# In the scan of the second layer, every fourth step's products of state and C move to GpSimd

## The diff under test

In each step with n % 4 == 1 (`pooled`) GpSimd multiplies the state with C, whose row now also lies in DRAM (`b_rows` has 32 rows) and comes by a broadcasting DMA into `csp`. In such a step nothing is spread into `CB`, and the decay of k = 1 goes there. `state` has two buffers by n % 2. TensorE sums a pooled step's products just ahead of those of the step two later (`order`); that step's product on VectorE writes the same buffer of `read` and so waits for `summed`. The loops of VectorE and TensorE are written out instead of `Fori`. All 16 gathers are issued after the last drive, into the memory of `xnT`. Outside `state_scan`, `b_row` and its copy by ScalarE have 32 partitions instead of 16, and the DRAM tensor 32 rows.

```diff
@@ -1281,9 +1281,10 @@
     RING = 4
     wide = lambda bank: ps[:, bank:bank + 2, :].rearrange("p b n -> p (b n)")
     with s.ctx:
+        csp = s.sb("c_spread", [P, 2, T])
         bsp = s.sb("b_spread", [P, RING, T])
         drive = s.sb("drive", [P, 2, G, T])
-        state = s.sb("state", [P, G, T])
+        state = s.sb("state", [P, 2, G, T])
         read = s.sb("read", [P, 2, G, T])
         zero = s.sb("zero", [P, CH], BF16)
         skip = read[:, 0]
@@ -1291,6 +1292,8 @@
         wo = g.wscan
         zeroed = s.sem("ss_zeroed")
         bloaded = [s.sem(f"ss_b_loaded{e}") for e in range(RING)]
+        cloaded = [s.sem(f"ss_c_loaded{e}") for e in range(2)]
+        pool_read = s.sem("ss_read_by_pool")
         spread = s.sem("ss_c_spread")
         decayd = s.sem("ss_decay")
         drived = s.sem("ss_drive")
@@ -1301,58 +1304,79 @@
         gatedd = s.sem("ss_gated")
         outd = s.sem("ss_out")
         outc = s.sem("ss_out_copied")
-        back = s.sb("back", [P, TILES, D])
+        back = g.xnT[:].rearrange("p (i d) -> p i d", d=D)
         got, addd = g.rows_back, s.sem("ss_added")
         block = s.ctx.enter_context(nc.Block())
 
+        UNITS = B * NS
+        pooled = lambda n: 0 <= n < UNITS and n % 4 == 1
+        reads_before = lambda n: G * len([m for m in range(n) if not pooled(m)])
+        spreads_until = lambda n: len([m for m in range(n + 1) if not pooled(m)])
+        order = [m for n in range(UNITS) if not pooled(n) for m in ([n - 2, n] if pooled(n - 2) else [n])]
+        sums_until = lambda n: order.index(n) + 1
+
         @block.sync
         def _(sp):
-            for n in range(B * NS):
+            for n in range(UNITS):
                 b, m = n // NS, n % NS
                 if n >= RING:
                     sp.wait_ge(drived, (n - RING) * G + G)
                 sp.dma_start(bsp[:, n % RING, :], b_rows[m, b * T:(b + 1) * T].partition_broadcast(P)).then_inc(bloaded[n % RING], 16)
+                if pooled(n):
+                    j = n // 4
+                    if j >= 2:
+                        sp.wait_ge(pool_read, (j - 1) * G)
+                    sp.dma_start(csp[:, j % 2, :], b_rows[NS + m, b * T:(b + 1) * T].partition_broadcast(P)).then_inc(cloaded[j % 2], 16)
             for e in range(RING):
-                sp.wait_ge(bloaded[e], 16 * B * NS // RING)
+                sp.wait_ge(bloaded[e], 16 * UNITS // RING)
+            for e in range(2):
+                sp.wait_ge(cloaded[e], 16 * UNITS // 8)
 
         @block.tensor
         def _(pe):
-            pe.sem_inc(summed, 1)
             pe.wait_ge(zeroed, 1)
             pe.wait_ge(g.const, CONSTANTS)
 
-            def spread_state(b, m):
-
-                n = m + b * NS
-                pe.wait_ge(readd, n * G + G)
+            def spread_state(n):
+                b, m = n // NS, n % NS
+                if n:
+                    pe.wait_ge(readd, reads_before(n))
+                if pooled(n - 1):
+                    pe.wait_ge(scand, n * G)
                 for half in range(2):
-                    mm = nc.tensor.matmul(ps[:, CB + half, :], t.seln[:, bass.ds(m + NS, 1), :].rearrange("k a p -> k (a p)"),
+                    mm = nc.tensor.matmul(ps[:, CB + half, :], t.seln[:, m + NS, :],
                                           t.bc[:, b * T + half * CH:b * T + (half + 1) * CH], start=True, stop=True)
                 mm.then_inc(spread, 1)
 
-            def sum_state(m, e, k):
-                pe.wait_ge(readd, m * G + (G + k + 1))
+            def sum_state(n, k):
+                if pooled(n):
+                    pe.wait_ge(pool_read, n // 4 * G + k + 1)
+                else:
+                    pe.wait_ge(readd, reads_before(n) + k + 1)
                 for half in range(2):
-                    mm = nc.tensor.matmul(ps[:, Y + 2 * k + half, :], g.ident[:], read[:, e, k, half * CH:(half + 1) * CH],
+                    mm = nc.tensor.matmul(ps[:, Y + 2 * k + half, :], g.ident[:], read[:, n % 2, k, half * CH:(half + 1) * CH],
                                           start=False, stop=False, skip_group_check=True)
                 if k == G - 1:
                     mm.then_inc(summed, 1)
 
             for b in range(B):
-                pe.wait_ge(ycopied, b * G)
+                if b:
+                    pe.wait_ge(ycopied, b * G)
                 for k in range(2 * G):
                     nc.tensor.matmul(ps[:, Y + k, :], zero[:, 0:P], zero[:], start=True, stop=False, skip_group_check=True)
-                spread_state(b, 0)
-                with pe.Fori(0, NS // 2 - 1) as i:
-                    for e in range(2):
-                        sum_state(i * 2 + (b * NS + e), e, 0)
-                        spread_state(b, i * 2 + (e + 1))
-                        sum_state(i * 2 + (b * NS + e), e, 1)
-                sum_state(b * NS + NS - 2, 0, 0)
-                spread_state(b, NS - 1)
-                sum_state(b * NS + NS - 2, 0, 1)
-                for k in range(G):
-                    sum_state(b * NS + NS - 1, 1, k)
+                spread_state(b * NS)
+                for n in range(b * NS, (b + 1) * NS):
+                    if pooled(n):
+                        continue
+                    if pooled(n - 2):
+                        for k in range(G):
+                            sum_state(n - 2, k)
+                    sum_state(n, 0)
+                    if n + 1 < (b + 1) * NS and not pooled(n + 1):
+                        spread_state(n + 1)
+                    sum_state(n, 1)
+                    if pooled(n + 1):
+                        spread_state(n + 2)
             for c in range(NCH):
                 pe.wait_ge(gatedd, (c // 2 + 1) * G)
                 if c >= 2:
@@ -1364,12 +1388,16 @@
 
         @block.scalar
         def _(act):
-            for b in range(B):
-                for m in range(NS):
-                    for k in range(G):
-                        act.wait_ge(scand, (b * NS + m) * G + (G + k))
-                        nc.scalar.activation(wide(DB), t.delta[:, k, b * T:(b + 1) * T], ACT.Exp,
-                                             scale=t.A[:, k, m:m + 1]).then_inc(decayd, 1)
+            for n in range(UNITS):
+                b, m = n // NS, n % NS
+                for k in range(G):
+                    bank = CB if pooled(n) and k else DB
+                    if bank == CB:
+                        act.wait_ge(readd, reads_before(n))
+                    elif n + k:
+                        act.wait_ge(scand, n * G + k - (1 if pooled(n - 1) and k == 0 else 0))
+                    nc.scalar.activation(wide(bank), t.delta[:, k, b * T:(b + 1) * T], ACT.Exp,
+                                         scale=t.A[:, k, m:m + 1]).then_inc(decayd, 1)
             for c in range(NCH):
                 act.wait_ge(outd, c + 1)
                 nc.scalar.copy(g.branchT[:, c * CH:(c + 1) * CH], ps[:, CB + c % 2, :]).then_inc(outc, 1)
@@ -1381,36 +1409,46 @@
                 for n in range(b * NS, (b + 1) * NS):
                     pool.wait_ge(bloaded[n % RING], (n // RING + 1) * 16)
                     for k in range(G):
-                        if n:
-                            pool.wait_ge(scand, n * G + k)
+                        if pooled(n - 2):
+                            j = n // 4
+                            pool.wait_ge(scand, (n - 2) * G + k + 1)
+                            pool.wait_ge(cloaded[j % 2], 16 * (j // 2 + 1))
+                            if n >= 4:
+                                pool.wait_ge(summed, sums_until(n - 4))
+                            nc.gpsimd.tensor_tensor(read[:, n % 2, k, :], state[:, n % 2, k, :], csp[:, j % 2, :],
+                                                    ALU.mult).then_inc(pool_read, 1)
+                        if n >= 2:
+                            pool.wait_ge(scand, (n - 2) * G + k + 1)
                         nc.gpsimd.tensor_tensor(drive[:, n % 2, k, :], t.du[:, k, b * T:(b + 1) * T], bsp[:, n % RING, :],
                                                 ALU.mult).then_inc(drived, 1)
-
-                for i in range(b * TILES // B, (b + 1) * TILES // B):
-                    nc.gpsimd.indirect_dma_start(back[:, i, :], None, expert_out,
-                                                 bass.IndirectOffsetOnAxis(ap=r.gather[:, i:i + 1], axis=0)).then_inc(got, 16)
+            for i in range(TILES):
+                nc.gpsimd.indirect_dma_start(back[:, i, :], None, expert_out,
+                                             bass.IndirectOffsetOnAxis(ap=r.gather[:, i:i + 1], axis=0)).then_inc(got, 16)
 
         @block.vector
         def _(dve):
 
-            dve.sem_inc(scand, G)
-            dve.sem_inc(readd, G)
             nc.vector.memset(zero[:], 0.0).then_inc(zeroed, 1)
             for b in range(B):
-                with dve.Fori(0, NS // 2) as i:
-                    for e in range(2):
-                        n = i * 2 + (b * NS + e)
```

(36 more changed lines are left out.)

## The computation

```python
dA = jnp.exp(delta[..., None] * A)
dBu = delta[..., None] * u[..., None] * Bm[:, :, None, :]
def step(h, inp):
    dA_t, dBu_t, C_t = inp
    h = dA_t * h + dBu_t
    y_t = jnp.einsum('bdn,bn->bd', h, C_t)
    return (h, y_t)
_, y = jax.lax.scan(step, h0, ...)
y = y.transpose(1, 0, 2) + u * D
out = y * jax.nn.silu(res) @ W_out
```

## Baseline

| what | before |
|---|---|
| median of three runs | 1802.97 us |
| the profiled execution's own time | 1803.92 us |
| its span | 1801.9 us |
| busy VectorE / TensorE / GpSimd / ScalarE | 1204.0 / 1300.7 / 509.8 / 772.4 us |
| scans, VectorE, line 1408 | 64, 146.3 us busy, 2286 ns each |
| products with C, VectorE, line 1412 | 64, 78.1 us busy, 1221 ns each |
| drives, GpSimd, line 1386 | 64, 150.3 us busy, 2352 ns each |
| decays, ScalarE, line 1371 | 64, 71.6 us busy, 1118 ns each |
| first and last scan start | 483.3 us, 714.1 us |

### Profiler output for the unedited kernel

One profiled execution on the slowest core, in us unless ns is written; L12 is line 12 of the kernel. 1 busy time (PEld: TensorE's weight loads), 2 busy tenths in 40 slices (PEclk: granted clock), 3 DMA queues, 4 the chain that ended last, 5 costly groups with the idle time before them and its releaser, 6 DMA issues. The chain is left out here.

```text
span 1801.9 us, 29654 instructions
## 1 busy us (share of the span) xinstructions
PE 1300.7 (72%) x9133; PEld 709.2 (39%) x9162; DVE 1204.0 (67%) x2860; ACT 772.4 (43%) x1818; POOL 509.8 (28%) x431
## 2 busy tenths in 40 slices
PE   2357881488666566527866987858999999998987
PEld 1135650335422222212216832224555555555433
DVE  4677878543599999767753567766666666666423
ACT  0015550022433232217862268825666666665232
POOL 0545558030366666304550025511000000000000
PEclk7569995599899899858988988979999999999999
DMA  5152101103522220161133513102010010100100
GB/s 183 57 184 81 30 24 39 31 25 122 183 81 70 70 80 26 35 175 44 51 70 107 148 50 71 33 12 67 15 28 21 23 27 12 28 21 20 42 0 23
DMA packets 105243, 108.48 MB, mean 60 GB/s; under 512 B 16007, under 2 KB 85159, under 8 KB 104423
## 3 DMA queue, kind: packets, MB, share of 16 engines
q1 hardware_dynamic: 97991, 92.76, 17.5%
q0 software_dynamic: 7168, 14.69, 2.8%
HBM read 67.42 MB, written 31.59 MB: 55 GB/s over the span
## 5 line engine op out<-in xcount | busy, mean ns | idle before, releaser
L741 DVE TENSOR_REDUCE negmax<-ps 128x1 f32<-128x1024 f32 (+7 forms) x256 | 184.1, 749 | 65.4 <-PE ps L664 37.6
L707 ACT ACTIVATE probs<-ps,negmax 128x1024 f32<-128x1024 f32 (+7 forms) x256 | 187.5, 739 | 41.4 <-DVE negmax L741 40.8
L1809 ACT ACTIVATE probs<-masked,negmax 128x256 f32<-128x256 f32 (+1 forms) x256 | 143.9, 562 | 135.4 <-DVE negmax L1875 130.2
L1386 POOL TENSOR_TENSOR drive<-du,b_spread 128x1024 f32<-128x1024 f32 x64 | 150.3, 2352 | 145.1 <-DMA b_spread<-b_rows 77.9
L1336 PE MATMUL ps<-read,ident 128*128 128x512 f32 x256 | 127.8, 622 | 48.9 <-DVE read L1412 48.9
L664 PE MATMUL ps<-Q,K 128*128 128x512 bf16 (+3 forms) x361 | 113.6, 371 | 50.6 <-ACT probs L707 41.8
L1408 DVE TENSOR_TENSOR_SCAN state<-ps,drive 128x1024 f32<-128x1024 f32 x64 | 146.3, 2286 | 5.5 <-POOL drive L1386 5.5
L1737 PE MATMUL ps<-ident,probs 128*128 128x128 f32 x640 | 121.2, 287 | 31.0 <-ACT farT L1817 30.5
L1371 ACT ACTIVATE ps<-delta,A 128x1024 f32<-128x1024 f32 x64 | 71.6, 1118 | 164.0 <-DVE state L1408 164.0
L804 POOL MEMSET combT<- 128x2048 bf16 x1 | 1.8, 1804 | 457.3 <-POOLq L1617 457.3
L1875 DVE CUSTOM_DVE_ANT_0 masked<-ps,mask 128x256 f32<-128x256 f32 (+1 forms) x256 | 121.9, 476 | 1.1 <-PE ps L1724 1.1
(11 more groups left out here) (321 smaller groups left out, 2790.3 us busy)
## 6 DMA issues: line engine op xcount, KB each, us to landing
b_spread<-b_rows SPq DMA_DIRECT2D x32, 512.0 KB, 3.7
dispatch<-zero_rows SPq DMA_DIRECT2D x17, 512.0 KB, 8.1
xb<-dispatch SPq DMA_DIRECT2D x34, 256.0 KB, 3.2
results<-yo SPq DMA_DIRECT2D x34, 256.0 KB, 2.4
w<-in_L_w SPq DMA_DIRECT2D x32, 256.0 KB, 3.6
VR<-V SPq DMA_DIRECT2D x256, 32.0 KB, 1.9
qk_parts<-parts SPq DMA_DIRECT2D x8, 384.0 KB, 2.8
Q<-qk_parts SPq DMA_DIRECT2D x48, 64.0 KB
```

The lines of the kernel that those rows point to most:

```text
L707: nc.scalar.activation(probs[:, u % PR, jt * P:T], src, ACT.Exp, bias=negmax[:, u % PR:u % PR + 1], accum_out=total[:, u % PR:u % PR + 1]) ...
L741: nc.vector.tensor_reduce(negmax[:, u % PR:u % PR + 1], src, AX.X, ALU.max, negate=True).then_inc(mx, 1)
L1386: nc.gpsimd.tensor_tensor(drive[:, n % 2, k, :], t.du[:, k, b * T:(b + 1) * T], bsp[:, n % RING, :], ALU.mult).then_inc(drived, 1)
L1809: nc.scalar.activation(probs[qt % 2][h][:, 0:m], masked[h][:, 0:m], ACT.Exp, bias=negmax[:, u:u + 1], scale=-1.0, accum_out=total[:, u:u + ...
```

## Forecast, written ahead of the run

VectorE was taken to bound the kernel where the change acts. Terms: -19.6 + 34 + 3.5 - 2.7 = +15 us, giving 1818 us; range 1808 to 1834 us, slower 0.86.

## Timing with the edit

Change in run time: +2.2%.

The changed kernel took 1844.62 us (median of four runs, 1837.24 to 1849.19) beside 1803.43 us for the kernel before (1801.43 to 1808.23). The ratio is 1.0221, 95% interval 1.0181 to 1.026: it is 41.2 us slower, more than the forecast of 1818 us and outside the range of 1808 to 1834 us. The profiled execution took 1843.67 us.

The account below looks back on a forecast made before the run.

Parts of the forecast that it names:

- The wait for the pooled sums: Scan, third step of each four: VectorE's first product waits for TensorE to sum the pooled pair; 4.3 us, eight times, 34 us.
- the spread and the three sums: Scan, TensorE: 5.9 us with latency against one VectorE scan of 2.3 us, a stall of about 3.6 us.
- a slow TensorE after a lull: Scan, around the pooled step: TensorE nearly idle, so its granted clock drops; about 0.7 us more per wait.
- The gain from fewer products: Scan, VectorE: 16 products of 1.22 us taken off it, -19.6 us.
- the gathers: End of the scan stage: 16 gathers at 1.25 us each land after the tail needs them; 3.5 us late.
- the gating: Middle of the scan, gating pair: probably runs without GpSimd beside it, 5.13 us against 2.36 us; 2.7 us back.

## Looking back

### Why the prediction was right in its direction and wrong in its size

**Main cause of the measured outcome.** The changed kernel is 41.2 us slower for two reasons that do not depend on each other. The larger, 30.8 us in the profiles, lies in the last layer, in code that the change does not touch: writing out VectorE's loops in the scan moved the attention loop of the last layer by 164 instructions in VectorE's stream, to a place where its instructions are fetched anew at every jump back to its start. The smaller, 12.6 us, lies in the scan: eight waits of 4.4 us for TensorE's sum of the pooled products cost more than the products taken off VectorE brought. The rest of the program took 3.4 us less in these profiles. Both were shown alone. With 48 memsets of columns that nothing reads at the start of VectorE's program and nothing else, the kernel before went from 1804.3 to 1853.4 us with its scan unchanged; with 76 of them the changed kernel went from 1844.6 to 1819.2 us. With a buffer of its own for GpSimd's products the changed kernel took 1813.6 us, and with both edits 1787.1 us.

**The step that failed** was the silent one: the sum of the prediction ended with the scan stage and put the rest of the program at nothing, without a reason. It added up to +15 us, and the stretch it covered measured +12.6 us; the last layer, which had no term, measured +30.8 us. The written-out loops of VectorE and TensorE stood in the diff and got no term. The loop of the last layer takes seven turns, and after each of its six jumps back VectorE sat for 3.0 us and soon after for 0.6 us with nothing missing (17.9 and 3.4 us, put down to issue); the profile's count of packets in the queue q14 for instructions rose from 43 to 74. The kernels that had the gaps show 73 or 74 packets, the two that had been mended with the 76 memsets 45, and the kernel before 43: about five packets more for each jump back. The gaps alone are not the 30.8 us. A turn takes 56.3 us in the kernel before. In the changed kernel the turns in which TensorE's granted clock stayed at 1.00 took 58.3 to 58.7 us, and the four in which it fell to 0.97 or 0.87 took 59.8 to 65.8 us. From these turns the estimate is 14 us for the six gaps, 2.3 us each, and 17 us that go with the lower clock behind four of them; no run had the one without the other. The Trainium skill, "Runtime: NRT & Kernel Launch", section "Instruction fetch mechanics", says that a taken branch to a target outside the window of instructions held forces a DMA fetch before execution goes on. The gap after each jump back agrees with it; it was 3.0 us here, and 5.2 us with the loop in another bad place. The same section has the refill in blocks of 16 KiB. The profile here shows 0.61 MB in 74 packets on one instruction queue, 8 KB each, and 16 KB each on the other (0.70 MB in 43); whether two of the small ones make one refill, no run shows.

**The wait for the pooled sums was right.** In every fourth step GpSimd makes the products (the pooled ones), and VectorE's product two steps later writes the same buffer. The prediction had TensorE reach the pooled pair only behind the spread and a sum that start when VectorE ends the product before, and put 4.3 us on each of eight waits, 34 us. Of the 4.3 us it gave 3.6 us to the spread and the three sums and 0.7 us to a slow TensorE after a lull. Measured were 34.9 us, 4.36 us each. The shortest was 3.73 us, where the granted clock was back at 1.00 before the three sums began and they took 5.32 us; the longest was 5.00 us, where it was 0.66 at their start and they took 6.08 us. So both parts were there.

**The gain from fewer products was a little small.** It was put at 19.6 us, sixteen products of 1.22 us (19.5 us, exactly). What is left of the 12.6 us after the waits (+34.9), the gathers (+3.7) and the gating (-2.8) is -23.2 us. Three scans in a row take 6.65 us, less than three times 2.28 us, and a scan with its product takes 3.48 us where it took 3.51 us; why, no run shows.

**GpSimd was rightly left out of the sum.** The prediction had each of its products early enough. Ten products of 2.35 us in about 25 us looked tight, and with the buffer of its own, when TensorE no longer held VectorE up in the steps, VectorE waited for GpSimd only at the very first scan (5.6 us, as before).

**The gathers and the gating were right.** The change issues all 16 gathers of the experts' rows after the last drive. Their delay was put at 3.5 us and measured 3.7 us (from the start of the last product to the first addition 8.2 us before, 11.9 us after). The two gating products after the first sequence went from 5.13 to 2.36 us, as forecast for a GpSimd that is not at work beside them.

**The range** held only errors of the scan stage. Its end of 1834 us left no room for a cost of 30.8 us elsewhere. With the last layer put back by the 76 memsets the changed kernel took 1819.2 us, close to the forecast of 1818 us. That is partly luck: in its profile the scan stage took 12.5 us more than in the kernel before, and the stretches ahead of it and behind it happened to take 0.9 and 1.7 us more.

### What to carry to other kernels

After a change that makes an engine's program longer or shorter, compare the profile stage by stage and not only where the diff is; a long loop much further on can be slower or faster for its place alone. The sign is idle time put down to issue at the same line after every jump back, together with more packets in an instruction queue. A few instructions without effect at the start of that engine's program tell whether it is the place. When work moves to a free engine but its result goes into a buffer of the rotation, ask when the reader of that buffer gets to it: here the second pooled product was done at 648.98 us in one group and TensorE began the pooled sums at about 653.3 us (an estimate: three sums took 5.32 us from 651.48 us on, and the first was that of another step). A separate buffer was worth 31 us.

### What the runs showed of the hardware that was not expected

- The place of one loop moved the whole kernel by up to 49 us: the last layer took 586.4 us with the loop in two places, 617 us in a third and 641.7 us in a fourth, for the same 1429 instructions of VectorE. In the built programs the loop of VectorE starts after 1781 instructions (586.4 us), 2021 (586.4 us), 1945 (617.2 us) and 1829 (641.7 us). Which places are good was not worked out. With the buffer of its own and the loop at 2021 the layer took 590.7 us without any such gap. Those 4.3 us lie behind the loop, whose turns took 56.3 us again: the rest of the layer took 176.7 us at a granted clock of 0.93, where the kernel before took 172.3 us at 0.97. Why the clock was lower there stays open.
- What a gap costs depends on what follows. A turn with its gaps took 2.3 us more while TensorE's granted clock stayed at 1.00, and up to 9.5 us more where it fell behind the gap (a mean of 0.68 over 4 us after the one at 1421.7 us, 0.87 over that turn).
- Scans that follow each other directly start about every 2.2 us (485.13 and 487.34 us in one group), although a scan by itself is recorded with 2.28 us.
